# Splitting features into f16 parts one propagation earlier, and unchecked register loads for tile addresses

## The diff under test

Features are split in the first propagation. In superblock s, ACT (`row_parts`) and GpSimd (`high_parts`) write the high parts of the features of superblock s-2 from `xs`, DVE (`rest_parts`) the low parts, and SP stores both scalings to two DRAM buffers; in the first propagation's last superblock SP loads the parts of blocks 0 to 5 into `v` as PE frees the tiles there. The parts of blocks 6 and 7 go straight into `v` in the second propagation's first superblock. GpSimd's constants and the zeroed buffer move behind the first propagation, since the parts use their memory; the column mean moves to the second half of its superblock; `xs` is reloaded after the parts are done; and two register loads lose their range.

```diff
@@ sync
             def rows(s):
                 sp.wait_ge(feat_out, s * 16 + 16)
+                if s:
+                    sp.wait_ge(parts_done, s)
                 sp.dma_start(xs[:], x_v[:, ds(s * SB, SB), :]).then_inc(xs_in, 16)
+            def store_parts(s):
+                sp.wait_ge(parts_done, s + 1)
+                for g in range(2):
+                    sp.dma_start(v2_v[g][:, s * SB:(s + 1) * SB, :], parts[g]).then_inc(parts_out, 16)
+            def load_parts(s):
+                sp.wait_ge(parts_out, (s + 1) * 32)
+                sp.wait_ge(ring_free, ((S - 1) * PAIRS + (s + 1) * CP) * 2 + RING)
+                for g in range(2):
+                    sp.dma_start(v[:, g, s * SB:(s + 1) * SB, :], v2_v[g][:, s * SB:(s + 1) * SB, :]).then_inc(v2_in[s], 16)
...
-                if c == 4 and s:
+                if c == 5 and s:
                     rows(s - 1)
+                if c == 6 and s > 1:
+                    store_parts(s - 2)
+                if s == S - 1 and c >= 4:
+                    load_parts(c - 4)
+            load_parts(4)
+            load_parts(5)
...
-                first_row = sp.value_load(itab[k][0:1, 1, i:i + 1], min_val=0, max_val=ROWS - P)
+                first_row = sp.value_load(itab[k][0:1, 1, i:i + 1])
...
-                owns = sp.value_load(itab[k][0:1, 0, i:i + 1], min_val=0, max_val=E - 1)
+                owns = sp.value_load(itab[k][0:1, 0, i:i + 1])
@@ gpsimd
-            with pool.Fori(0, S, 1) as s:
-                finish_rows(s)
+            def high_parts(s, out, tile):
+                pool.wait_ge(feat_ready, s + 1)
+                for t in range(SB):
+                    nc.gpsimd.tensor_scalar(out[:, tile + t, 0:F], xs[:, t, :],
+                                            mant[:, 1, s * SB + t:s * SB + t + 1], None, ALU.mult).then_inc(part_hi[1], 1)
+            finish_rows(0)
+            for s in range(2, S):
+                if s > 2:
+                    pool.wait_ge(parts_out, (s - 2) * 32)
+                high_parts(s - 2, parts[1], 0)
+                finish_rows(s - 1)
+            pool.wait_ge(ring_free, (S * PAIRS - CP) * 2 + RING)
+            high_parts(S - 2, v[:, 1], (S - 2) * SB)
+            finish_rows(S - 1)
...
@@ scalar
+            def row_parts(s, out, tile, ts):
+                for t in ts:
+                    nc.scalar.activation(out[:, tile + t, 0:F], xs[:, t, :], ACT.Copy,
+                                         scale=mant[:, 0, s * SB + t:s * SB + t + 1]).then_inc(part_hi[0], 1)
...
+                    if s > 1 and p in (1, 2):
+                        row_parts(s - 2, parts[0], 0, (2 * p - 2, 2 * p - 1))
...
             for p in range(PAIRS):
-                if 2 * p in FG:
-                    act.wait_ge(f_in[FG.index(2 * p)], 16)
-                high_parts(feats, 2 * p, QUARTERS[0:HI_ACT[p]])
                 positive_masks(0, 2 * p, S * PAIRS + p, p, coded=True)
@@ vector
+            def rest_parts(s, out, tile, g, ts):
+                for t in ts:
+                    dve.wait_ge(part_hi[g], s * SB + t + 1)
+                    ins = nc.vector.scalar_tensor_tensor(out[g][:, tile + t, F:2 * F], xs[:, t, :],
+                                                         mant[:, g, s * SB + t:s * SB + t + 1],
+                                                         out[g][:, tile + t, 0:F], ALU.mult, ALU.subtract)
+                if g == 0 and t == SB - 1:
+                    ins.then_inc(parts_done, 1)
...
+                    if s > 1 and 2 <= p < 6:
+                        rest_parts(s - 2, parts, 0, (1, 1, 0, 0)[p - 2], (0, 1) if p % 2 == 0 else (2, 3))
...
             for p in range(PAIRS):
-                if 2 * p in FG:
-                    dve.wait_ge(f_in[FG.index(2 * p)], 16)
-                low_parts(feats, 2 * p, PAIRS + p + 1, QUARTERS[HI_ACT[p]:],
-                          QUARTERS[0:HI_ACT[p]]).then_inc(v2_done, 1)
...
+                negative_masks(0, 2 * p, S * PAIRS + p, p, coded=True)
+                if p == 0:
+                    read_squares(S - 1)
...
+                if p in (2, 3):
+                    if p == 2:
+                        dve.wait_ge(ring_free, (S * PAIRS - CP) * 2 + RING)
+                    rest_parts(S - 2, (v[:, 0], v[:, 1]), (S - 2) * SB, 3 - p, range(SB))
@@ tensor
             for p in range(PAIRS):
-                pe.wait_ge(v2_done, p + 1)
+                if p < PAIRS - 2 * CP and p % CP == 0:
+                    pe.wait_ge(v2_in[p // CP], 32)
+                if p >= PAIRS - 2 * CP:
+                    pe.wait_ge(parts_done, p // CP + 1)
                 sums(acc1[0], 2 * p, S * PAIRS + p, p, first_ready(S) if p == 0 else None)
...
-                for t in (2 * p, 2 * p + 1):
-                    mm = nc.tensor.matmul(bank[7][:, 0:F], meancol[:].to_broadcast([P, P]), feats[:, t],
-                                          start=(t == 0), stop=(t == T - 1))
+                for t in range(4 * p - 2 * PAIRS, 4 * p - 2 * PAIRS + 4):
+                    if t in FG:
+                        pe.wait_ge(f_in[FG.index(t)], 16)
+                    if t >= 0:
+                        mm = nc.tensor.matmul(bank[7][:, 0:F], meancol[:].to_broadcast([P, P]), feats[:, t],
+                                              start=(t == 0), stop=(t == T - 1))
```

More of the change, by code:

```diff
@@ L79, in program @@
         feat_dram = nc.dram_tensor("feat_dram", (N, F), F32, kind="Internal").ap()
+        v2_dram = [nc.dram_tensor(f"v2_dram{g}", (N, 2 * F), F16, kind="Internal").ap() for g in range(2)]
         thr_dram = nc.dram_tensor("thr_dram", (T, P), F32, kind="Internal").ap()
@@ L186, in program @@
         expert = wflat[:, 96:96 + NT]
+        parts = [scr[:].bitcast(F16).rearrange("p (t d) -> p t d", t=SB), t1[:].bitcast(F16)[:, :, 2 * F:4 * F]]
         below = t1[:, 2, F:F + P // 2].bitcast(BF16)
@@ L244, in program @@
         colmean_in = sem("colmean_in")
-        v2_done, weights_in = sem("v2_done"), sem("weights_in")
+        weights_in = sem("weights_in")
+        part_hi = [sem("part_hi_act"), sem("part_hi_pool")]
+        parts_done, parts_out = sem("parts_done"), sem("parts_out")
+        v2_in = [sem(f"v2_in{k}") for k in range(S - 2)]
         w1_in, bounds_done, w1_split, z_ready = sem("w1_in"), sem("bounds_done"), sem("w1_split"), sem("z_ready")
@@ L269, in program @@
         out_v = out.rearrange("(t p) d -> p t d", p=P)
+        v2_v = [d.rearrange("(t p) d -> p t d", p=P) for d in v2_dram]
         feat_v = feat_dram.rearrange("(t p) d -> p t d", p=P)
@@ L372, in _ @@
                     store_features(S - 2)
+                    sp.wait_ge(code_done, S * PAIRS)
+                    for h in range(2):
+                        sp.dma_start(w1s[h], W1[h * (E // 2):(h + 1) * (E // 2)].rearrange("e d h -> d e h")).then_inc(w1_in, 16)
                     rows(S - 1)
-            sp.wait_ge(code_done, S * PAIRS)
-            for k in range(2):
-                sp.dma_start(w1s[k], W1[k * (E // 2):(k + 1) * (E // 2)].rearrange("e d h -> d e h")).then_inc(w1_in, 16)
             store_features(S - 1)
@@ L381, in _ @@
                 clear(n)
-            sp.wait_ge(v2_done, PAIRS)
             sp.wait_ge(mean_done, 1)
@@ L432, in _ @@
             pool.drain().then_inc(const_done, 1)
[L433 to L442, removed]
             pool.dma_start(wrs[:], Wr).then_inc(w_in, 16)
@@ L527, in finish_rows @@
                 row_scales(s)
-            with pool.Fori(0, S, 1) as s:
-                finish_rows(s)
+            def high_parts(s, out, tile):
[12 more added lines that the diff above has]
+            finish_rows(S - 1)
+            pool.wait_ge(parts_out, (S - 2) * 32)
+            nc.gpsimd.memset(scr[:], 0.0)
+            nc.gpsimd.memset(ones, 1.0)
+            nc.gpsimd.memset(below, 1.0)
+            nc.gpsimd.iota(steps, [[1, NT]], base=0, channel_multiplier=0, allow_small_or_imprecise_dtypes=True)
+            nc.gpsimd.iota(here, [[1, 1]], base=0, channel_multiplier=1, allow_small_or_imprecise_dtypes=True)
+            nc.gpsimd.tensor_copy(identh, ident[:])
+            pool.drain()
+            nc.gpsimd.affine_select(out=below, in_=below, compare_op=ALU.is_gt, fill=0.0,
+                                    base=0, pattern=[[1, P]], channel_multiplier=-1)
+            pool.drain().then_inc(route_const, 1)
+            pool.wait_ge(ring_free, S * PAIRS * 2 + RING)
+            high_parts(S - 1, v[:, 1], (S - 1) * SB)
             pool.wait_ge(bounds_done, 1)
@@ L572, in store_routed @@
                     pool.dma_start(out_v[:, s * SB:(s + 1) * SB, :], x2[s]).then_inc(routed_out, 16)
-            pool.wait_ge(v2_done, PAIRS)
+            pool.wait_ge(parts_done, S)
+            pool.wait_ge(feat_out, 16 * S + 16)
             rows2(0)
@@ L662, in superblock @@
                     positive_masks(s, 2 * p, s * PAIRS + p, p)
+                    if s > 1 and p == 1:
+                        act.wait_ge(feat_ready, s - 1)
+                        if s > 2:
```

(49 more changed lines are left out.)

## The program it belongs to

```python
e = leaky_relu(x @ a[:F] + (x @ a[F:]).T, 0.2)
U = softmax(where(adj > 0, e, NEG_INF), axis=1)
feat = shrink(mix(x, U @ x, x * rowsum(U * 0.5 * U)), 1e-6)   # first propagation
pu = U @ feat                                                  # second propagation
x = x + mix(feat, pu, h0, rowsum)
x = x + sum_over_top2(w_e * (gelu(xn @ W1[e] + b1[e]) @ W2[e] + b2[e]))   # xn = layernorm(x)
```

## Where the time went without the edit

| | |
|---|---|
| time, median of 3 runs | 850.31 us |
| profiled execution, its own time | 855.04 us |
| its span | 853.3 us |
| mean granted TensorE clock | 0.958 |
| busy: PE, PE weight loads, DVE, ACT, POOL | 750.9, 711.2, 654.3, 636.9, 213.5 us |
| chain of waits that ended last: PE, DVE, issue, ACT, SP queue | 56%, 17%, 7%, 5%, 5% |
| share of that chain in DVE's low parts (L867) | 2% |
| share of that chain in the three SP lines L401 to L403 | 1% each |

### Profiler output for the unedited kernel

How to read it: one execution, slowest core, us unless ns; L and a number is a source line. 1 busy time by engine, 2 the same in 40 slices (tenths; PEclk the granted TensorE clock), 3 DMA queues, 4 the chain that set the end, 5 groups by cost and what they waited for, 6 DMA issues and landing times.

```text
span 853.3 us, 31889 instructions
## 1 busy us (share of the span) xinstructions
PE 750.9 (88%) x12471; PEld 711.2 (83%) x12471; DVE 654.3 (77%) x2051; ACT 636.9 (75%) x1119; POOL 213.5 (25%) x360
## 2 busy tenths in 40 slices
PE   0838899999699999995979898999989998797897
PEld 0837899999699999995979897899889997686676
DVE  6579999999689999997779989656777668453455
ACT  2559999999599999985665776777777876564443
POOL 3078220110011020202011324050474107501700
PEclk9669999999899999997898999999999999999899
DMA  8065567777667786716922313463166512754101
GB/s 247 15 210 161 197 216 233 251 230 220 212 196 236 221 272 209 225 40 205 381 66 67 109 57 113 137 190 102 42 167 185 172 51 88 234 149 127 47 17 38
DMA packets 105363, 135.15 MB, mean 158 GB/s; under 512 B 7897, under 2 KB 62209, under 8 KB 105217
## 3 DMA queue, kind: packets, MB, share of 16 engines
q1 hardware_dynamic: 89600, 114.40, 43.0%
q0 software_dynamic: 5680, 14.19, 5.6%
q10 hardware_dynamic: 9936, 4.53, 1.9%
HBM read 109.67 MB, written 23.41 MB: 156 GB/s over the span
## 4 chain that ended last, share of the span: by engine, by line
PE 56%; DVE 17%; issue 7%; ACT 5%; SPq 5%; DMA 3%; DVEq 3%; POOLq 2%; POOL 2%; ACTq 0%
PE bank L1444 36%; DVE ring L900 5%; PE bank L1614 3%; PE bank L1599 3%; PE bank L1567 3%; PE bank L1464 3%; DVE v L867 2%; DVE z L881 2%; PE bank L1555 2%; ACT ring L624 2%; PE bank L1570 1%; SPq L403 1%; PE bank L1428 1%; SPq L402 1%; SPq L401 1%
## 5 line engine op out<-in xcount | busy, mean ns | idle before, releaser
L1444 PE MATMUL bank<-v,ring 128*128 128x128 f16 x8192 | 548.5, 221 | 56.1 <-DVE ring L900 32.4
L1444 PEld LDWEIGHTS bank<-v,ring 128*128 128x128 bf16 x8192 | 494.1, 98 | 68.0 <-issue 43.5
L624 ACT ACTIVATE ring<-edges,kpow 128x512 bf16<-128x512 int8 x512 | 351.1, 719 | 127.9 <-PE bank L1444 98.6
L900 DVE TENSOR_SCALAR ring<-edges,kpow 128x512 bf16<-128x512 int8 x512 | 237.2, 492 | 74.1 <-PE bank L1444 48.5
L1450 PE MATMUL bank<-sq,ring 128*128 128x6 bf16 x2048 | 284.4, 168 | 0.0
L1450 PEld LDWEIGHTS bank<-sq,ring 128*128 128x128 bf16 x2048 | 196.7, 96 | 0.0
L881 DVE TENSOR_SCALAR z<-thr,f 128x512 uint8<-128x512 f32 x256 | 113.7, 486 | 1.0
L552 POOL DMA_INDIRECT z_dram<-edges,wts x48 | 50.3, 1048 | 172.8 <-DVE wts L1182 123.2
L705 ACT ACTIVATE edges<-bank,edges,bound 128x128 f32<-128x128 f32 x138 | 54.7, 446 | 11.2 <-PE bank L1555 11.1
L890 DVE SCALAR_TENSOR_TENSOR edges<-bank,z 128x256 uint32<-128x256 uint32 x128 | 54.0, 422 | 9.6 <-DVE z L881 0.5
L487 POOL TENSOR_TENSOR loc<-loc,wts 128x16 f32<-128x16 f32 x8 | 1.8, 224 | 234.0 <-DVE loc L908 234.0
(11 more groups left out here) (269 smaller groups left out, 826.2 us busy)
## 6 DMA issues: line engine op xcount, KB each, us to landing
stage<-in_adj SPq DMA_DIRECT2D x43, 1024.0 KB, 5.5
nat<-in_adj SPq DMA_DIRECT2D x21, 1024.0 KB, 5.5
edges<-w_dram SPq DMA_DIRECT2D x69, 256.0 KB
z_dram<-scr SPq DMA_DIRECT2D x18, 512.0 KB, 6.0
edges<-z_dram SPq DMA_DIRECT2D x69, 64.0 KB
y_dram<-edges ACTq DMA_DIRECT2D x69, 64.0 KB, 2.6
edges<-in_x SPq DMA_DIRECT2D x4, 512.0 KB, 6.9
thr<-thr_dram SPq DMA_DIRECT2D x8, 256.0 KB, 6.6
```

The source lines that it names most:

```text
L624: nc.scalar.activation(by_tile(ring[:, 0, (2 * p + q) % 4, :]), by_pair(codes8[:, ds((jt + q) * N + s * W, W)]), ACT.Relu, scale=kpow[:, 0 ...
L900: nc.vector.tensor_scalar(by_tile(ring[:, 1, (2 * p + q) % 4, :]), by_pair(codes8[:, ds((jt + q) * N + s * W, W)]), float(NEG), kpow[:, 2, ...
L1444: mm = nc.tensor.matmul(acc[t][:, g * F:(g + 1) * F], lhs, v[:, g, jt + q, k * F:(k + 1) * F], start=lead and g + k == 0 and t % 2 == 0, s ...
```

## Measured

New time over old: 0.9752, so faster.

The changed kernel takes 830.13 us (median of 4 runs, 828.03 to 830.40) against 850.23 us before (4 runs, 849.90 to 852.75): a ratio of 0.9752, 95% interval 0.9727 to 0.9776, so 20.1 us less. The two profiled executions differ by 25.1 us of span (853.3 and 828.2), mostly because the one of before ran 4.8 us above its median (855.04 us); lengths of stages come from the spans, the total from the medians.

The account below looks back on a forecast made before the run. The prediction took PE, waiting for DVE's masks amid splitting, to bound the second propagation's first superblock, and SP's late weight issue the last routed tiles. Sum: 850.3 - 15 + 6 - 4 = 837, taken as 838 us, range 827 to 848.

Parts of the forecast that it names:

- The term for that stage: Second propagation's first superblock: 60 us falls to some 45 us, a superblock like the next plus the column mean; 15 us less.
- PE's stop: Second propagation's first superblock: PE waits 11.9 us for DVE's masks, 8.6 us at the start while features return and are split.
- The cost in the first propagation: Six superblocks of the first propagation take on the splitting, DVE's 2.5 us slack about used up: 1 us each, 6 us together.
- The term for the unchecked loads: Last group of routed tiles: shorter SP issue per tile gives back half of PE's 8.8 us wait for expert weights, 4 us.
- The side of "slower": First propagation: DVE and ACT become the limit, six superblocks lose 3.5 us each (21 us), giving 853 us; chance of slower 0.07.

## Afterwards

### Why the prediction was right, and where its terms were off

The forecast was 838 us, from 827 to 848, as the sum of three terms: 15 us less in the second propagation's first superblock, 6 us more in the first propagation, 4 us less in the last routed tiles. Measured: 830.13 us, 20.1 us less. The direction was right, and the runs bear out the mechanism of both gains, though both were too small. The size of the loss came out, but its mechanism wasn't shown.

**The main cause** is that splitting the features no longer stands in the DVE queue (and ACT's) of the second propagation's first superblock. That superblock and the one after it went from 59.6 + 40.5 to 41.3 + 38.0 us, 20.8 us less. When the changed kernel was given the same ACT and DVE operations back there, on constant data that nothing waits for, these two took 53.2 + 41.5 us and the kernel 845.32 us: 15.4 of the 20.8 us came back, with PE at a clock of 0.97 and no wait of it over 1.6 us in the first of them. So most of the gain is the work itself. Three quarters is on the high side, as that run added 21.1 us to DVE's busy time where the change had taken 17.3 us away; in that proportion it would be 12.6 us, an estimate.

**The term for that stage was under-sized, 15 us against 20.8.** The prediction saw a superblock like the next one plus the column mean, "some 45 us with overlap and small waits"; the stage took 41.3 us, since the mean's matmuls add only 8.9 us of PE (it had allowed 12.2, from rows at a lower clock) and DVE's 29.93 us stay well under PE's. And the following superblock, which the sum held constant, gained 2.5 us: PE's longest wait there for DVE's masks fell from 3.0 to 1.4 us, and its clock rose from 0.92 to 1.00. At its head DVE waits for a load of features that GpSimd issues when the last parts are done. With the splitting gone from the stage it is issued at 421.71 us, 7.9 us before that superblock begins, where it had been 1.0 us, so it lands in time.

**What the prediction said of PE's stop** was partly wrong. It put the 8.6 us at the start down to features that "come back and are split". In the chain of the kernel before, what ends it is the finishing of the last features, which stood in front of the third pair's masks in DVE's queue: ACT waits for GpSimd's scales until 391.84 us, evacuates and scales, DVE adds and clamps until 397.7 us, and PE goes on at 398.26 us. Moving that finishing later in the kernel before removed the stop (longest wait 2.0 us) and took 5.3 us off its stage (59.6 to 54.3 us), yet the kernel took 850.22 against 851.38 us. The superblock after it lost 4.2 us, because DVE there waited 8.7 us, where it had been 4.5, for the load of features at its head: it took 8.34 us to land, where it had been 4.17. So the place of the finishing matters too, and its 5.3 us are near the 5.4 of the 20.8 us that the returned work left open; but no run has both, and how these divide among the stop, the lost clock (0.86 before, 0.97 with the work put back) and the loads was not separated.

**The cost in the first propagation came out near its size, 5.3 us where 6 were foreseen; its mechanism is open.** The profiled execution shows 3.9 us (276.4 to 280.3), but three kernels with the old first propagation took 276.4, 274.8 and 275.0 us and three with the new one 280.3, 281.1 and 280.8: means of 275.4 and 280.7. The prediction gave 1 us to each of six superblocks because DVE had only 2.5 us left in 40. The loss isn't spread like that: superblocks 2, 3 and 5 (counted from 0) lose 1.3 to 1.4 us each, superblock 4 loses 0.8, and 6 and 7 lose 0.2 or nothing. Nor does PE wait for DVE there in any of the three new kernels. Its waits there add up to between 6.7 and 7.4 us in the old ones and to between 10.5 and 11.4 us in the new ones, but at most 0.9 us of them are for ACT, and for the rest the profile names no cause. No run took one engine's share away, so that DVE or ACT sets the loss isn't shown, and the match in size may be luck.

**The term for the unchecked loads was under-sized, 4 us against 6.2 to 6.4.** Putting the ranges of the two register loads back alone cost 6.4 us (836.56 against 830.13), taking them from the kernel before alone gave 6.2 us (845.23 against 851.38). The prediction took half of the 8.8 us that PE waited for expert weights. But a tile took the SP queue at least 2.42 us with the ranges and about 1.85 us without, and with that SP is no longer the pace: PE's wait fell to 0.5 us, and SP now waits for PE to free tiles (5.9 us, 12 times, where it was 1.2 us, twice, with only the ranges put back). Almost the whole wait was SP's, not half. The last superblock took 74.9 to 76.4 us in three profiled kernels with ranges and 68.5 to 68.7 us in three without.

The sum by what was measured: -20.8 + 5.3 - 6.3 = -21.8, against 20.1 us less between the medians; the remaining 1.7 us are of the size by which stretches of equal code differ between profiled executions (274.8 to 276.4 us in the old first propagation).

The side of "slower", DVE and ACT losing 3.5 us in each of six superblocks, did not come: the six superblocks lose 0.9 us each on average.

### What to carry to other kernels

When a pass needs its input in a converted form, convert it where it is produced and keep the work out of the queue that feeds the consumer, if the engines that convert have slack there: here the conversion, with 22.6 us on DVE and ACT in its new place, cost 5.3 us there, and its leaving the old place freed most of 20.8. Before moving the wait that the profile names longest, look at what stands behind the moved work in every queue: here the move took 5.3 us off its own stage and lost 4.2 us in the next, where a load had to land first and took twice as long as before. Where a queue issues transfers at addresses from registers, count the gap between issues and not only the issue: a range test on two loads per tile was a quarter of SP's time per tile, and that was the pace of the stage.

### What the runs showed of the hardware that was not expected

A register load with its range costs SP about 0.29 us more than one without: (2.42 - 1.85) / 2 per load, by the shortest times between weight issues.

The same load of 256 KB of features, issued from GpSimd's queue, took 4.17 us to land while the DMA share was 0.73, and 8.07, 8.34 and 9.17 us in three kernels while it was 1.01 or 1.02.

GpSimd took 899 ns on average for a one-input scaling of 128x128 from float32 to float16 in the first propagation (681 ns from 384 to 430 us), where DVE had taken 279 ns in the kernel before, over the same shape and types:

```profile
L861 DVE TENSOR_SCALAR v<-stage,mant 128x128 f16<-128x128 f32 x27 | 6.6, 279 | 0.0
```

The Trainium skill, "GPSIMD Engine Reference", section "Engine selection", puts GpSimd at about half of VectorE's speed for two inputs and calls one input roughly line rate; for this small tile the runs show 2.4 to 3.2 times DVE's duration, and the measurement decides. DVE, which uses these results, shows no wait for GpSimd in the first propagation, where GpSimd was busy for only 9.06 of 40.30 us.
